# Cross-attention with keys on the partitions: scores by head in fp32, exact maximum spread by a small product, no transposed probabilities

### What is the reference?

```python
x = x + _L0_xattn_ref(_layernorm(x), ctx_1024, ctx_1024, Wq, bq, Wk, bk, Wv, bv, Wo, bo, ln_gamma, ln_beta)
...
q = (query @ Wq + bq).reshape(b, sq, 16, 64)
k = (key @ Wk + bk).reshape(b, 2048, 16, 64)
v = (value @ Wv + bv).reshape(b, 2048, 16, 64)
scores = jnp.einsum('bqhd,bkhd->bhqk', q, k) / TEMP        # TEMP = 8
attn = jax.nn.softmax(scores, axis=-1)
out = jnp.einsum('bhqk,bkhd->bqhd', attn, v).reshape(b, sq, 1024)
out = out @ Wo + bo + residual
return layernorm(out) * ln_gamma + ln_beta
```

### What does the change do?

The scores are now made with keys on the partitions and queries along the free axis, one head at a time, as 16 fp32 products of 128 keys x 128 queries, with the two halves of the keys on the two halves of the rows of TensorE. For that the keys of the second half are projected with the heads in exchanged places (weights of 192 columns instead of 128) and the queries are also kept with the heads exchanged. q and k are no longer split into parts. ScalarE copies the scores from PSUM to SBUF. VectorE takes the maximum over the blocks of keys by halving; TensorE transposes the remaining 128 x 128 block, VectorE reduces it, and a product of a matrix of ones with the maxima on a diagonal puts each query's maximum on all partitions. VectorE subtracts it, ScalarE takes the exponential, VectorE sums by halving, and two products with ones sum over the partitions behind the product with the values; the division by the sum is done on that product's result. The probabilities come out as the product with the values wants them, so the 32 transposes and their copies are gone. The product with the values of a unit comes at the end of the same unit. Keys are moved from PSUM by ScalarE, formerly by VectorE.

```diff
-        kT = [view(o + i * CTX, CTX, one_pass=True) for i in range(2)]
-        o += 2 * CTX
-        pbuf = [view(o + h * CTX, CTX) for h in range(2)]
+        kT = [view(o + i * CTX, CTX) for i in range(2)]
         o += 2 * CTX
         pT = [view(o + h * CTX, KC, P) for h in range(2)]
         o += 2 * CTX
...
         o += PAIRS * T
         wq_sb = view(o, C, P)
         o += C * P
-        wk_sb = [view(o + i * C * P, C, P, one_pass=True) for i in range(2)]
-        o += 2 * C * P
-        wk_in = view(o, C, P)
+        W3 = 3 * P // 2
+        wk_sb = [view(o + i * C * W3, C, W3, one_pass=True) for i in range(2)]
+        o += 2 * C * W3
+        wk_in = view(o, C, W3)
+        o += C * W3
...
+        KV = ("k0", "v0", "v1", "v2", "v3", "k1", "k2", "k3")
+        KV_FIRST = ("k0", "v0", "v1", "k1", "v2", "v3", "k2", "k3")
+        def kv(n, item):
+            return n * 8 + (KV if n else KV_FIRST).index(item) + 1
+        def kv_bank(n, item):
+            return 4 + kv(n, item) % 2
...
+        SPREAD_BANK, SIDE_BANK = 6, 7
+        OUT_BANK = (5, 0)
+        def pv_bank(j):
+            return 7 if j < NU - 1 else 4
...
+            w = slice(0, P) if kb < KB // 2 else slice(P // 2, W3)
...
-                    if turn_unit is not None and i < 32 // 3 + (kb < 3):
...
-        def turn_p(pe, j, t):
...
-        def scores(pe, j, half):
...
+            last.then_inc(q_filled, 1)
+        def scores(pe, j, h):
+            if 2 * j + h:
+                pe.wait_ge(scores_out, 2 * (2 * j + h))
+            if h == 0:
+                pe.wait_ge(kv_evac, kv(j, "k3"))
+                pe.wait_ge(q_ready, j + 1)
+            for kc in range(KC // 2):
+                for half in range(2):
+                    a = 64 * (h if half == 0 else 1 - h)
+                    k0 = (half * KC // 2 + kc) * P
+                    last = nc.tensor.matmul(psum[:, 2 * half + kc // 4, kc % 4 * P:kc % 4 * P + P], kT[j % 2][a:a + 64, k0:k0 + P],
+                                            qT[a:a + 64, j % 2, half, :], start=True, stop=True)
+            last.then_inc(scores_ready, 1)
+        def turn_max(pe, j, h):
+            if h == 0 and j + 1 < NU:
+                pe.wait_ge(q_ready, j + 2)
+            pe.wait_ge(smax_ready, 2 * j + h + 1)
+            nc.tensor.transpose(psum[:, SIDE_BANK, 3 * P:4 * P], tmax[:, 0:P], C_("ident")).then_inc(smax_moved, 1)
+        def spread_max(pe, j, h):
+            pe.wait_ge(mdiag_ready, 2 * j + h + 1)
+            nc.tensor.matmul(psum[:, SPREAD_BANK, 0:P], ones[:, :], mdiag[:, :], start=True, stop=True).then_inc(smax_moved, 1)
 
         def mix_values(pe, j):
 
             m = j // 2
-            pe.wait_ge(pT_v, 4 * j + 4)
-            pe.wait_ge(pT_a, 4 * j + 4)
-            pe.wait_ge(v_evac, 8 * m + 8)
+            pe.wait_ge(kv_evac, kv(2 * m + 1, "v3"))
             for kc in range(KC):
+                if kc == 0 or kc == KC // 2:
+                    pe.wait_ge(exp_ready, 4 * j + 3 + (kc > 0))
                 for h in range(2):
                     a = j % 2 * P + 64 * h
-                    last = nc.tensor.matmul(psum[64 * h:64 * h + 64, 6 + h, 0:P], vslot(8 * m + kc // 2)[:, kc % 2, a:a + 64],
-                                            pT[h][:, kc, :], start=kc == 0, stop=kc == KC - 1)
+                    nc.tensor.matmul(psum[64 * h:64 * h + 64, pv_bank(j), 0:P], vslot(8 * m + kc // 2)[:, kc % 2, a:a + 64],
+                                     pT[h][:, kc, :], start=kc == 0, stop=kc == KC - 1)
+            pe.wait_ge(sum_ready, 2 * j + 2)
+            for h in range(2):
+                last = nc.tensor.matmul(psum[64 * h:64 * h + 64, pv_bank(j), P:2 * P], ones[:, 0:64], tsum[h],
+                                        start=True, stop=True)
             last.then_inc(pv_done, 1)
 
...
-            for j in range(NU):
+            for j in range(NU - 1):
                 n = j + 1
                 scores(pe, j, 0)
-                if j:
...
+                project_k(pe, n, 0)
                 scores(pe, j, 1)
-                if n < NU:
...
+                project_q(pe, n)
+                project_v(pe, 4 * n, (0,))
+                turn_max(pe, j, 0)
+                project_v(pe, 4 * n, (1,))
+                spread_max(pe, j, 0)
+                project_v(pe, 4 * n + 1)
+                turn_max(pe, j, 1)
+                project_v(pe, 4 * n + 2)
+                spread_max(pe, j, 1)
+                project_v(pe, 4 * n + 3)
+                for kb in range(1, KB):
+                    project_k(pe, n, kb)
+                mix_values(pe, j)
+            j = NU - 1
+            scores(pe, j, 0)
+            pe.wait_ge(wo_arrived, 32)
+            out_proj(pe, 0, range(0, 3))
+            scores(pe, j, 1)
+            out_proj(pe, 0, range(3, 5))
+            pe.wait_ge(head_done, NU - 1)
+            turn_max(pe, j, 0)
+            out_proj(pe, 0, range(5, 7))
+            spread_max(pe, j, 0)
+            out_proj(pe, 0, (PAIRS - 1,)).then_inc(x0_filled, 1)
+            pe.wait_ge(scores_out, 4 * NU)
+            out_proj(pe, 1, range(0, 2))
+            turn_max(pe, j, 1)
+            out_proj(pe, 1, range(2, 4))
+            spread_max(pe, j, 1)
+            out_proj(pe, 1, range(4, PAIRS - 1))
+            mix_values(pe, j)
+            pe.wait_ge(head_done, NU)
...
-        def evac_k_dve(dve, n, kb):
...
         def evac_q_dve(dve, n):
-            dve.wait_ge(kq_filled, kq(n, "q"))
...
+            dve.wait_ge(q_filled, n + 1)
+            q, turned = [qT[:, n % 2, i, :] for i in range(2)]
+            link(dve, nc.vector.tensor_scalar(q, psum[:, SIDE_BANK, 2 * P:3 * P], K_("x0_bq", n % PAIRS), None, ALU.add))
+            nc.vector.tensor_copy(turned[0:64, :], q[64:P, :])
+            nc.vector.tensor_copy(turned[64:P, :], q[0:64, :]).then_inc(q_ready, 1)
+        def halved_dve(dve, t, op):
+            for n in (512, 256):
+                link(dve, nc.vector.tensor_tensor(t[:, 0:n], t[:, 0:n], t[:, n:2 * n], op))
+        def largest_dve(dve, j, h):
+            dve.wait_ge(scores_out, 2 * (2 * j + h) + 2)
+            halves = [pT[h][:, i * KC // 2:(i + 1) * KC // 2, :].rearrange("p q t -> p (q t)") for i in range(2)]
+            link(dve, nc.vector.tensor_tensor(tmax, halves[0], halves[1], ALU.max))
+            halved_dve(dve, tmax, ALU.max)
+            nc.vector.tensor_tensor(tmax[:, 0:P], tmax[:, 0:P], tmax[:, P:2 * P], ALU.max).then_inc(smax_ready, 1)
+        def spread_dve(dve, j, h):
+            dve.wait_ge(smax_moved, 4 * j + 2 * h + 1)
+            link(dve, nc.vector.reduce_max(smax[:, :], psum[:, SIDE_BANK, 3 * P:4 * P], AX.X))
+            nc.vector.tensor_scalar(mdiag, C_("ident"), smax[:, 0:1], None, ALU.mult).then_inc(mdiag_ready, 1)
+        def shift_dve(dve, j, h):
+            dve.wait_ge(smax_moved, 4 * j + 2 * h + 2)
+            for i in range(2):
+                part = pT[h][:, i * KC // 2:(i + 1) * KC // 2, :]
+                nc.vector.tensor_tensor(part, part, per_row(psum[:, SPREAD_BANK, 0:P], KC // 2),
+                                        ALU.subtract).then_inc(shifted, 1)
+        def sums_dve(dve, j, h):
+            if h:
+                dve.wait_ge(sum_ready, 2 * j + 1)
+            dve.wait_ge(exp_ready, 4 * j + 2 * h + 2)
+            halves = [pT[h][:, i * KC // 2:(i + 1) * KC // 2, :].rearrange("p q t -> p (q t)") for i in range(2)]
+            link(dve, nc.vector.tensor_tensor(tadd, halves[0], halves[1], ALU.add))
+            halved_dve(dve, tadd, ALU.add)
+            nc.vector.tensor_tensor(tsum[h], tadd[:, 0:P], tadd[:, P:2 * P], ALU.add).then_inc(sum_ready, 1)
 
         def heads_dve(dve, j):
             b, hp = j // PAIRS, j % PAIRS
             dve.wait_ge(pv_done, j + 1)
-            for h in range(2):
...
+            mixed, sums = [psum[:, pv_bank(j), i * P:(i + 1) * P] for i in range(2)]
+            link(dve, nc.vector.reciprocal(hinv, sums))
+            link(dve, nc.vector.tensor_tensor(hnum, mixed, hinv, ALU.mult))
+            nc.vector.tensor_scalar(attnT[:, hp, b * P:(b + 1) * P], hnum, K_("x0_bv", hp), None, ALU.add).then_inc(head_done, 1)
 
...
             for j in range(NU):
                 n = j + 1
+                if j:
+                    heads_dve(dve, j - 1)
+                largest_dve(dve, j, 0)
                 if n < NU:
-                    split_wk_dve(dve, n)
+                    evac_q_dve(dve, n)
+                spread_dve(dve, j, 0)
+                largest_dve(dve, j, 1)
+                shift_dve(dve, j, 0)
                 if j == PAIRS - 1:
                     split_ctx_dve(dve, 1, 1)
-                largest_dve(dve, j, 0)
...
+                spread_dve(dve, j, 1)
+                shift_dve(dve, j, 1)
...
+        def evac_k_act(act, n, kb):
+            item = f"k{kb}"
+            act.wait_ge(kv_filled, kv(n, item))
+            hp = n % PAIRS
+            bias = K_("x0_bk", hp) if kb < KB // 2 else bk_turned[:, hp:hp + 1]
```

(215 more changed lines are left out.)

83 lines of the change are left out of this document (25 added, 58 removed).

### Where does the old version spend its time?

The page is one execution under the profiler, slowest core; times in us unless marked ns, Lnnn a source line. Parts: engine busy times, 40 slices in busy tenths (PEclk is TensorE's granted clock), DMA queues, the critical chain, the costliest instruction groups (busy, mean ns, idle before and its releaser), DMA issues.

```text
span 1450.9 us, 22709 instructions
## 1 busy us (share of the span) xinstructions
PE 1337.4 (92%) x9394; PEld 1121.1 (77%) x9394; DVE 909.8 (63%) x1195; ACT 628.5 (43%) x787; POOL 12.0 (1%) x18
## 2 busy tenths in 40 slices
PE   7999999999999999776789999999885859999998
PEld 6888888788888886555567777777643639999997
DVE  5666565666565555578558888888625377544443
ACT  4423233333333333452357777777402134555442
POOL 0000000000000000000000000000100000000000
PEclk9999999999999999877689999999997889999999
DMA  7100001301010011201049999999930214555452
GB/s 267 37 16 30 23 30 44 117 16 30 15 30 16 15 63 55 87 30 61 29 166 341 343 344 344 348 348 345 341 132 8 83 62 175 176 188 186 174 183 92
DMA packets 35464, 195.50 MB, mean 135 GB/s; under 512 B 3504, under 2 KB 3760, under 8 KB 15664
## 3 DMA queue, kind: packets, MB, share of 16 engines
q1 hardware_dynamic: 33040, 185.31, 35.0%
q0 software_dynamic: 2336, 8.91, 1.8%
HBM read 193.68 MB, written 0.52 MB: 134 GB/s over the span
## 4 chain that ended last, share of the span: by engine, by line
PE 85%; DVE 9%; issue 2%; ACT 2%; DMA 1%; POOL 0%; DVEq 0%; SPq 0%; POOLq 0%; ACTq 0%
PE psum L2033 13%; PE psum L446 13%; PE psum L394 12%; PE psum L1468 8%; PE psum L1471 4%; PE psum L1488 4%; PE psum L423 4%; PE psum L485 4%; PE psum L471 3%; PE psum L2015 3%; PE psum L1491 2%; PE psum L2046 2%; PE psum L1865 1%; PE psum L1500 1%; PE psum L914 1%
## 5 line engine op out<-in xcount | busy, mean ns | idle before, releaser
L394 PE MATMUL psum<-arena_r 128*128 128x512 f32 x768 | 241.4, 453 | 7.4 <-ACT arena_r L704 7.3
L1529 DVE TENSOR_TENSOR arena_r<-ring,arena_r 128x2048 fp32r<-128x2048 f32 x96 | 219.6, 2290 | 37.9 <-ACT arena_r L1523 37.6
L446 PEld LDWEIGHTS psum<-ring_r,arena_r 128*128 128x128 f32 x1536 | 185.6, 192 | 6.5 <-issue 5.7
L1523 ACT CAST arena_r<-ring 128x2048 fp32r<-128x2048 f32 x96 | 183.5, 1913 | 15.7 <-PE psum L1471 11.1
L446 PE MATMUL psum<-ring_r,arena_r 128*128 128x256 f32 x1536 | 189.0, 284 | 0.4 <-ACT ring L690 0.4
L2033 PE MATMUL psum<-arena_r 128*128 128x256 f32 x1536 | 184.5, 283 | 1.1 <-DVE arena_r L2092 1.1
L2033 PEld LDWEIGHTS psum<-arena_r 128*128 128x128 f32 x1536 | 184.4, 192 | 1.2 <-issue 1.2
L394 PEld LDWEIGHTS psum<-arena_r 128*128 128x128 f32 x768 | 141.1, 190 | 53.9 <-issue 8.8
L1988 DVE TENSOR_TENSOR arena_r<-ring,arena_r 128x2048 fp32r<-128x2048 f32 x44 | 100.9, 2292 | 117.0 <-ACT arena_r L1983 117.0
L423 PE MATMUL psum<-cst,arena 128*128 128x128 f32 x512 | 133.6, 271 | 0.5 <-DVE arena L586 0.5
L1468 PE MATMUL psum<-arena_r 128*128 128x512 f32 x512 | 132.5, 401 | 1.3 <-issue 1.3
(11 more groups left out here) (301 smaller groups left out, 1687.6 us busy)
## 6 DMA issues: line engine op xcount, KB each, us to landing
ring<-in_stream SPq DMA_DIRECT2D x151, 1024.0 KB, 4.8
arena<-in_ctxT POOLq DMA_DIRECT2D x8, 1024.0 KB, 10.9
arena<-in_ctxT SPq DMA_DIRECT2D x7, 1024.0 KB, 8.8
arena<-in_wk SPq DMA_DIRECT2D x16, 256.0 KB, 2.7
wv_in<-in_wv SPq DMA_DIRECT2D x8, 512.0 KB, 3.5
arena<-in_wq SPq DMA_DIRECT2D x16, 256.0 KB, 2.7
arena<-in_wo SPq DMA_DIRECT2D x2, 1024.0 KB, 6.1
row<-in_rows SPq DMA_DIRECT2D x1, 1320.0 KB, 14.9
```

The lines of the kernel that those rows point to most:

```text
L394: last = nc.tensor.matmul(bank, wk_sb[wp][:, c, :], cx[xp][kb][:, c, :], start=c == wp == xp == 0, stop=c == C - 1 and xp == 1)
L446: last = nc.tensor.matmul(bank[:, q * T:(q + 1) * T], cx[xp][kc // 4][:, c, kc % 4 * P:(kc % 4 + 1) * P], wv_sb[wp][:, c, :], start=c == w ...
L1523: nc.scalar.copy(mwhi[p % MB], ring[k % RING][:, :]).then_inc(moe_hi, 1)
L1529: nc.vector.tensor_tensor(mwlo[p % MB], ring[(BLK_MOE + p) % RING][:, :], mwhi[p % MB].bitcast(fp32), ALU.subtract).then_inc(moe_lo if p < ...
```

### What were the times without the change?

| | |
|---|---|
| time, median of 3 runs | 1454.56 us (1453.97 to 1456.73) |
| the profiled execution | 1452.7 us, span 1450.9 us |
| PE busy over the span | 1337.4 us (92%) |
| DVE busy | 909.8 us (63%) |
| ACT busy | 628.5 us (43%) |
| chain that ended last | PE 85%, DVE 9% |
| first layer | from the start to about 588 us |

### What did the forecast say?

The prediction took TensorE to bound the changed stage. 22 us less over 16 units (1.4 each) and 2 us more in the last unit gave -20 us, 1434.5 us, range 1418 to 1450.

### Did it help?

Change in run time: -1.7%.

The changed kernel takes 1430.55 us (median of 4 runs, 1428.54 to 1431.69) against 1454.26 us before (median of 4 runs taken with them, 1453.42 to 1456.73): 23.7 us less, ratio 0.9833 with an interval of 0.9816 to 0.9850.

The account below looks back on a forecast made before the run.

Parts of the forecast that it names:

- Only TensorE's own work counts in a unit.: In the changed stage TensorE is busy for all 34.34 us of a unit, so only its work counts, unless small steps starve it.
- The transposes cost 3.5 us a unit.: On TensorE in each unit, 32 transposes are removed at 0.11 us each, 3.5 us less a unit.
- The fp32 scores run side by side on two row halves, 0.057 to 0.067 us a pass, 0.4 to 1.1 us more a unit.: On TensorE, 64 passes on two row halves take 3.6 to 4.3 us a unit against 3.2, 0.4 to 1.1 more.
- that case: Fp32 score row halves not side by side: 0.11 us a pass, 3 us more a unit, kernel near 1482 us.
- the upper price of 0.067: Highest price of a score pass on TensorE, in us, taken from the mixer's row tiles as 2.14/32.
- The lower price of 0.057: Lowest price of a score pass on TensorE, in us, from the product with the values, 3.65/64, two tiles side by side.
- The turns, spreading products and sums cost 0.9 us a unit.: On TensorE, two turns of the maximum, two spreading products and the sums: about 8 passes of 0.11, 0.9 us more.
- With some tenths for new waits, 1.4 us a unit, 22 us over 16.: Net saving of a unit after some tenths for waits at new semaphores: 1.4 us, 22 us over 16 units.
- the forecast sum of 1.5 to 2.2: Net TensorE time saved in a unit, in us, before allowing for new waits; the low end is 3.5 - 1.1 - 0.9.
- The last unit loses 3.65 us and gains 2 back.: In the last unit the product with the values no longer fills a wait (3.65 us lost); fewer transposes return about 2.

### Why was the prediction right, and the terms of it that were off?

The change replaces 32 transposes of 128 x 128 a unit by other products. The forecast was 1434.5 us (range 1418 to 1450), 20 us faster; measured were 1430.55, 23.7 us faster. The main cause is the TensorE time of the transposes. In a steady unit of the layer TensorE is busy for 100% of the time before and after, and a unit fell from 34.34 to 32.24 us: some 3.7 us of transposes are gone and some 1.7 us of new products came, and 15 units gain this. Transposes put back into the changed kernel, with nothing else changed and nobody reading them, brought a unit to 35.89 us and the kernel to 1489.36 (a single run). Taken out of the kernel before, with the copies, so that the product with the values read untransposed probabilities, they brought a unit to 30.57 us and the kernel to 1397.81 (a single run).

**"Only TensorE's own work counts in a unit."** Right. The chain of waits of a steady unit is TensorE from end to end in both kernels, and the small steps of the maximum (turn, reduce, spread, shift) never made it wait there. VectorE was busy for 20.73 us of a unit before and 20.37 after, and with the transposes put back and VectorE still at 20.39 the unit was longer than before the change, so relief of VectorE paid nothing.

**"The transposes cost 3.5 us a unit."** Slightly low. The three later key blocks took 11.92 us with them and 8.19 without, 3.73 us. The forecast took 0.11 us each from a place where they ran back to back; among the matmuls they cost 0.114 to 0.118 (3.65 and 3.77 for 32).

**"The fp32 scores run side by side on two row halves, 0.057 to 0.067 us a pass, 0.4 to 1.1 us more a unit."** The mechanism and the sum were right: 0.062 a pass, 3.98 us for both heads against 3.19, 0.8 more. This was the step on which the sign hung. With both key halves on the same 64 rows a pass took 0.118 us, a unit 35.80 and the kernel 1488.03 us, 2.3% slower than before. The forecast had put the kernel near 1482 for that case. The Trainium skill, TensorEngine Tiling (Array Packing), section Theoretical Speedup, states up to 2x for a dimension of at most 64; this case's runs agree, with 1.89 (3.77 to 1.99 us a head).

But the upper price of 0.067 was misread. It came from 32 passes of the mixer on four row tiles of 32 rows, at a granted clock of 0.50 (1.2 GHz), while the units run at 1.00 (2.4 GHz). The windows of two stretches of that line in the kernel before (us, then busy us of PE, PEld, DVE, ACT and POOL, granted clock, DMA share, GB/s):

```profile
671.59:673.68 2.09, 2.09 (x36) 1.86 (x40) 0.00 (x0) 0.93 (x2) 0.00 (x0) 0.50 0.03 8
661.86:663.93 2.07, 2.06 (x65) 1.87 (x64) 1.82 (x8) 0.60 (x1) 0.00 (x0) 1.00 0.38 51
```

At 1.00, 64 such passes took 2.07 us, 0.032 each. So that row gave no upper bound for two row halves at full clock, and that 0.062 fell below 0.067 is luck. The lower price of 0.057, from two column halves at full clock, was the sound one.

**"The turns, spreading products and sums cost 0.9 us a unit."** Right: 2 x 0.11 + 2 x 0.22 + 0.22 = 0.88. The rest of the chain shifts by little: the query projection, now behind the row-tiled scores, took 1.09 instead of 0.89 us, the values 11.49 instead of 11.71. The sum is -3.73 + 0.79 + 0.88 + 0.20 - 0.22 = -2.1 us a unit.

**"With some tenths for new waits, 1.4 us a unit, 22 us over 16."** This term was mis-sized. It measured 2.1 us a unit: the forecast sum of 1.5 to 2.2 had it, and the tenths taken off for waits weren't there. It holds for 15 units and not for 16, as the last one projects no next keys and is the tail, for which the forecast had a term of its own. Units 1 to 14 alone gave 30.3 us: 14 x 2.10 = 29.4, and 0.9 us less waiting for the second entry's context. The 0.9 says nothing: in another execution with the same code there (only the last unit's order differed) that wait was 1.6 us longer.

**"The last unit loses 3.65 us and gains 2 back."** The first half was right: the product with the values of a unit no longer fills the wait for the maximum of the last one, and now lies in its own unit. The second half was wrong. The tail, from the first scores of unit 15 to the next layer, took 34.43 us before and 35.70 after, 1.3 longer. The step that failed was to look at TensorE's transposes and not at VectorE's order: VectorE did the first entry's output normalization (544.3 to 548.1 us) ahead of the last sums, and TensorE stood 5.5 us waiting for them. With the normalization moved behind the heads the wait was 1.6 us and the tail 32.75, 1.7 shorter than before the change, close to the 2 that were forecast. That kernel took 1426.57 us, beside 1453.27 for the kernel before; the totals don't separate it from the changed kernel.

**Not in the forecast.** The key weights are now loaded with 192 columns in two transfers, ahead of the context, whose transfer on the chain begins at 2.80 us, not 1.68. Where only 128 columns were loaded (both key halves on the same rows) it began at 1.68 again. Unit 0 began at 36.59 to 37.57 us in three profiled executions with the two transfers, and at 35.04 to 35.50 in three with one, so most of the +1.2 us of the start is theirs, though each varies by up to 1 us. The five layers that the change doesn't touch took 3.4 us more in the profiled execution. They aren't a cost of the change as far as these runs show: over six profiled executions, with the same code there, they took from 862.5 to 869.8 us. So the units gained some 10 us more than forecast (15 x 2.1 + 0.9 for 16 x 1.4), and that was mostly offset by a start, a tail and other layers that took 1.2, 3.3 and 3.4 us more than forecast, and the total came closer than its parts. That closeness is luck.

### What carries over to other kernels?

Where TensorE is busy for all of a stage, price every instruction on it, transposes too: one of 128 x 128 between matmuls cost 0.114 to 0.118 us here and hid nowhere. Scores made with keys on the partitions come out as the product with the values wants them. They were worth it here because a contraction of 64 rows was laid on both row halves of TensorE; on one half the same scores took 3.6 us more a unit, more than the 2.1 us that the whole change gains. When a price is taken from another stage, take the granted clock of that stage with it: the same passes cost 0.032 us at 1.00 and 0.067 at 0.50. In the last unit, where no other work covers the chain, look at the order of the engine that was not critical in the units before: work that nobody waits for belongs behind what TensorE needs.

### What did the runs show of the hardware?

The cost of a pass depended on what ran before it. Twelve passes of the key projection took 2.98 us right behind the row-tiled scores, and 8.19 / 3 = 2.73 us each among their like, 0.25 less; the query projection took 1.09 us behind the scores and 0.89 behind a full-array product. The Trainium skill, TensorEngine Tiling (Array Packing), section Key Properties, states that changing the tiling mode drains the engine. These rows agree with a cost of that kind, 0.2 to 0.25 us, but no run here isolates it, as no run changes the tiling ahead of these passes and nothing else.

The untouched layers varied in part with the granted clock. They took 3.4 us more in the changed kernel's profiled execution, and TensorE was busy 2.4 us longer there (770.6 for 768.2) with the same 5002 instructions. The same 32 passes of one of these layers, in windows of the kernel before and of the changed one (columns as in the windows above):

```profile
1047.34:1055.90 8.56, 8.55 (x32) 6.99 (x32) 0.00 (x0) 0.58 (x1) 0.00 (x0) 0.83 1.02 383
```

```profile
1021.61:1031.60 9.99, 9.97 (x32) 7.97 (x32) 0.00 (x0) 0.58 (x1) 0.00 (x0) 0.71 1.02 387
```

The mean granted clock was 0.83 in one and 0.71 in the other, between the two levels of 2.4 GHz (1.0) and 1.2 GHz (0.5), so the lower level lasted longer in the second; that stretch alone was 1.4 us longer. Ahead of it, in both, TensorE had waited 4.06 us for a normalization and done only 8 transposes (1.97 us). A difference of 2 or 3 us in layers that a change doesn't touch says nothing here.
